# Value products of two key tiles run in one row on TensorE, in a two-layer attention and expert kernel

### What does this kernel compute?

```python
def _L0_attn_ref(x, Wqkv, Wo, bo):            # B, T, D, H = 8, 512, 256, 16
    q, k, v = jnp.split(x @ Wqkv, 3, axis=-1)
    ...
    q, k = apply_rope(q), apply_rope(k)
    q = q / jnp.sqrt(jnp.sum(q * q, axis=-1, keepdims=True) + 1e-06)
    k = k / jnp.sqrt(jnp.sum(k * k, axis=-1, keepdims=True) + 1e-06)
    attn = jnp.einsum('bthd,bshd->bhts', q, k) / math.sqrt(HD)
    attn = jax.nn.softmax(attn, axis=-1)
    out = jnp.einsum('bhts,bshd->bthd', attn, v).reshape(b, t, d)
    return out @ Wo + bo

def _L0_ffn_ref(x, ...):
    x = x + _msa(_layernorm(x, ln1_w, ln1_b), w_qkv, w_proj)   # second attention, without rope
    x = x + _moe_mlp(_layernorm(x, ln2_w, ln2_b), gate_w, gate_b, w1, w2)  # best of 8 experts
    return x

x = L0_attn_x
x = _layernorm(x + _L0_attn_ref(x, ...), axis=-1)
x = _layernorm(x + _L0_ffn_ref(x, ...), axis=-1)
```

### What does the change do?

`pv_quad` says which quads' value products TensorE issues in a quad of the stage, always after its second chunk. Before, it was one quad, two behind the scores. Now, for all batches but number 7 (`LAST_A`), nothing is issued in the even quads and two quads, three and two behind the scores, in the odd ones. Nothing else differs: the instructions are the same ones, and so are the buffers and the waits.

```diff
         def pv_quad(n, q):
 
-            projected, attended, finished = batches(n)
-            if q < 2:
-                return [] if finished is None else [(finished, QUADS - 2 + q)]
-            return [] if attended is None else [(attended, q - 2)]
+            _, attended, finished = batches(n)
+            b, at = (finished, QUADS - 2 + q) if q < 2 else (attended, q - 2)
+            if b is None:
+                return []
+            if b != LAST_A:
+                return [(b, at - 1), (b, at)] if at % 2 else []
+            return [(b, at)]
```

### What does the profiler show before the change?

The page is one execution under the profiler, slowest core; times in us unless marked ns, Lnnn a source line. Parts: engine busy times, 40 slices in busy tenths (PEclk is TensorE's granted clock), DMA queues, the critical chain, the costliest instruction groups (busy, mean ns, idle before and its releaser), DMA issues. The chain is left out here.

```text
span 1317.2 us, 19863 instructions
## 1 busy us (share of the span) xinstructions
PE 1210.1 (92%) x6662; PEld 618.6 (47%) x6662; DVE 844.1 (64%) x1944; ACT 881.5 (67%) x1570; POOL 275.7 (21%) x210
## 2 busy tenths in 40 slices
PE   4699999899999998999999999999785999999996
PEld 2233333233333332343434343434233899999995
DVE  5256577376564778888878788888773544444442
ACT  1488778678777666676766666766562567777775
POOL 3113222213211010121222222222121122221211
PEclk8799999899999999999999999999897999999998
DMA  5264242241344031214131313121749122112110
GB/s 167 71 163 106 92 147 87 86 145 61 116 144 144 17 112 51 87 42 109 40 113 50 113 49 113 50 88 59 230 147 277 40 72 57 57 50 61 53 50 5
DMA packets 102235, 122.54 MB, mean 93 GB/s; under 512 B 8882, under 2 KB 87986, under 8 KB 102131
## 3 DMA queue, kind: packets, MB, share of 16 engines
q1 hardware_dynamic: 79302, 89.12, 21.8%
q10 hardware_dynamic: 18400, 19.27, 4.9%
q0 software_dynamic: 4432, 12.87, 3.3%
HBM read 46.89 MB, written 24.27 MB: 54 GB/s over the span
## 5 line engine op out<-in xcount | busy, mean ns | idle before, releaser
L740 ACT ACTIVATE w_space<-bank 128x512 f32<-128x512 f32 x1024 | 552.1, 601 | 245.1 <-PE bank L510 232.3
L943 DVE TENSOR_REDUCE negm<-bank 128x1 f32<-128x512 f32 x512 | 329.4, 681 | 85.7 <-PE bank L545 85.1
L510 PE MATMUL bank<-w_space 96*128 96x512 bf16 (+1 forms) x1024 | 325.6, 383 | 38.0 <-DMA w_space<-work_space 14.2
L530 PE MATMUL bank<-w_space 128*32 128x512 f32 x2048 | 275.1, 609 | 3.1 <-DVE w_space L1099 3.1
L545 PE MATMUL bank<-w_space 96*128 96x512 bf16 x512 | 197.6, 386 | 12.9 <-DVE negm L943 11.1
L510 PEld LDWEIGHTS bank<-w_space 96*128 96x128 bf16 (+1 forms) x1024 | 91.5, 99 | 236.1 <-ACT w_space L740 139.6
L695 PE MATMUL bank<-w_space,work_space 128*128 x624 | 141.0, 379 | 0.0
L545 PEld LDWEIGHTS bank<-w_space 96*128 96x128 bf16 x512 | 49.6, 97 | 190.0 <-DVE negm L943 137.0
L576 PE MATMUL bank<-work_space,wqkv_sb 128*128 128x512 f32 x256 | 124.7, 612 | 7.3 <-DMA wqkv_sb<-in_w_qkv_dram 6.2
L1388 POOL TENSOR_TENSOR work_space<-w_space,work_space 128x1024 bf16<-128x1024 f32 x32 | 69.0, 2156 | 270.7 <-ACT work_space L783 161.8
L695 PEld LDWEIGHTS bank<-w_space,work_space 128*128 128x128 f32 x624 | 115.6, 190 | 14.1
(11 more groups left out here) (155 smaller groups left out, 1282.7 us busy)
## 6 DMA issues: line engine op xcount, KB each, us to landing
w_space<-work_space SPq DMA_DIRECT2D x372, 128.0 KB
w_space<-in_w_dram SPq DMA_DIRECT2D x14, 1024.0 KB, 15.1
work_space<-rows_dram SPq DMA_DIRECT2D x39, 256.5 KB, 2.6
work_space<-in_x_t_dram ACTq DMA_DIRECT2D x8, 512.0 KB, 3.6
work_space<-in_x_dram ACTq DMA_DIRECT2D x8, 512.0 KB, 4.6
x_dram<-xo SPq DMA_DIRECT2D x16, 256.0 KB, 4.6
h_dram<-row_sb SPq DMA_DIRECT2D x16, 256.0 KB, 3.9
work_space<-h_dram ACTq DMA_DIRECT2D x8, 512.0 KB, 3.9
```

The source lines that it names most:

```text
L510: nc.tensor.matmul(bank[:, :], k_stack[0:rows, b % 2, HEADS_AT_ONCE * g + j, kt * P:(kt + 1) * P], q_stack[0:rows, b % 2, HEADS_AT_ONCE * ...
L530: last = nc.tensor.matmul(pv_bank[VW * j:VW * (j + 1), :], v_aug[:, 1 - b % 2, at:at + VW], probs[:, q % PROBS, j, :], start=(kt == 0), st ...
L740: nc.scalar.activation(probs[:, q % PROBS, j, :], st_bank(b, c)[0][:, :], ACT.Exp, scale=SCALE).then_inc(exps, 1)
L943: ve.tensor_reduce(negm[:, c // TT, c % TT:c % TT + 1], mx_ring.bank(b, (g, c))[:, :], axis=AX.X, op=ALU.max, negate=True).then_inc(mx_rin ...
```

### How long did it take before?

| what | value |
|---|---|
| median of three runs | 1321.78 us (1318.96 to 1325.94) |
| profiled execution, its own time | 1318.96 us |
| its span | 1317.2 us |
| TensorE (PE) busy | 1210.1 us, 92% |
| TensorE weight loads (PEld) busy | 618.6 us, 47% |
| VectorE (DVE) busy | 844.1 us, 64% |
| ScalarE (ACT) busy | 881.5 us, 67% |
| GpSimd (POOL) busy | 275.7 us, 21% |
| L530, value products, PE | 2048 instructions, 275.1 us busy |

### What was predicted before the run?

TensorE was taken to bound both attention layers. Savings of 11 us less some 4 us of waits in the first, and 13 us less 12 in the second, summed to 8 us off: 1314 us, range 1298 to 1331.

### Faster or slower?

Change in run time: +3.4%.

The kernel became slower: 1367.99 us (median of four runs, 1362.88 to 1371.01) against 1322.12 us in runs beside them (1318.96 to 1325.94). The ratio is 1.034, with a 95% interval of 1.030 to 1.038.

What follows compares the result with a forecast made beforehand.

Steps and rivals of the forecast that it cites:

- A pair saves TensorE 0.2 us.: Two quads in a row: one entry (0.09 us) and an estimated 0.1 us of filling and draining go; at most 24 us.
- TensorE bounds both layers, since it is busy 94 and 97%.: Both attention layers: TensorE sets the pace, busy 94% of a stretch of the first and 97% of one of the second.
- The first layer keeps 7 of 11 us, as the projections spread the scores.: First layer: most of 56 pairs' 11 us is saved, less some 4 us of waits for exponentials.
- The second layer loses where the pair starves VectorE, 0.4 us a pair in half of the pairs, 12 us in all.: Second layer: starving hurts only where tasks are light, about half of 64 pairs; 13 us saved, 12 us given back.
- The waits between engines.: Waits counted: some 4 us for exponentials in the first layer, VectorE starved about 0.4 us a pair in the second.
- The clock.: Both attention layers: TensorE was read as running at full clock; no change of clock was counted.
- The strongest way to the other side: Second layer: VectorE sets most pairs' pace, 0.5 us lost in each of 64, 1338 us; slower by over 0.5%: chance 0.25.

### Why was the prediction wrong?

**The main cause.** The two kernels differ in where TensorE adds up the value products. Before, every quad (four heads against one tile of 128 keys) held one quad of them; with the change the even quads hold none and the odd ones two in a row. In the second layer TensorE's matmuls wait for memory banks that VectorE (which takes maxima) and ScalarE (which takes exponentials) empty, and the value products of the even quads had filled that waiting. The change put them elsewhere: in one such place about 1.1 us of work left an even quad, and the time went down by only 0.27 us, while the odd quad grew by 0.86 us. An ordinary stage of the second layer (one batch's attention) went from 68.4 to 74.9 us; the whole layer lost 51.9 us, and TensorE's idle time in it behind VectorE's maxima alone rose from 9.6 to 28.0 us. With VectorE's maxima at half length the change cost 27 us of the kernel instead of 46, and the second layer lost 31.3 us; with ScalarE's exponentials halved too it cost 12 us, and the second layer lost 24.9 us. So the consumers' pace is shown as the cause of about half of that layer's loss. The other half is read from the profiles alone, as waits that no length of a tile changes and a lower clock.

**The forecast.** It said 1314 us, 8 us faster, with 1298 to 1331 as the range. The kernel took 1368 us. Step by step:

- *A pair saves TensorE 0.2 us.* Held. The pair holds it for 1.86 us, against two quads of 1.00 and a second entry of 0.09, and pulling it apart cost the first layer 1.85 us a stage, 0.23 us a pair. With cheap consumers the first layer's stages fell from 48.33 to 47.02 us.
- *TensorE bounds both layers, since it is busy 94 and 97%.* This is the step that failed. It is true of the first layer before the change: eight scores, two quads of products and a projection there add up to 5.64 us by the distances between starts (8 times 0.217, 2 times 1.09, 1.72), and the measured interval is 5.65. In the second the busy share hid waiting, since a lone matmul counts 0.38 us where it costs 0.22. By the same distances the stage holds, as an estimate, about 63 us of TensorE's work (128 scores and maxima 27.8, products 17.4, projections 13.8, transposes and the rest about 4) and took 68.3, so 5 us a stage were waits already. The Trainium skill, Perfetto Trace Analysis, Identifying the Most-Contended Engine, says that matmul busy share is no good measure of how near TensorE is to its limit, because the instructions are pipelined. This case agrees: 97% busy stood beside 7 to 8% of waiting.
- *The first layer keeps 7 of 11 us, as the projections spread the scores.* Mis-sized. The waits of the scores for ScalarE took all of it: a stage stayed at 48.3 us. A run of five scores costs 1.29 us with exponentials of 604 ns and 1.09 us with exponentials of 386 ns.
- *The second layer loses where the pair starves VectorE, 0.4 us a pair in half of the pairs, 12 us in all.* Wrong place and size. The loss is in the quads left bare: with the pair broken up inside the odd quad and the even quads still bare, the kernel took 1382 us, not less than 1368.
- *The waits between engines.* The sum had no term for a wait that the products were covering. Once a stage a small transpose, NG0, needs a bank that VectorE empties. The time from the matmul ahead of it was 2.2 us with a quad of products in between and 2.2 us without, so those products had cost nothing there. This one uncovered wait and the clock behind it cost 2.3 to 4.0 us in batches 9 to 13.
- *The clock.* It was read as full and taken to stay so. TensorE spent 68 us of the second layer at 1.2 GHz, 10 before, worth up to 29 us. The Trainium skill, TensorE: Matmul & The Clock Gate, A second HAM failure mode, describes short idle times between groups of matmuls, as banks are cycled, that make the clock swing between its two levels. The trace agrees in kind: with one wait taken away by moving NG0 two chunks later, falls of the clock appeared at other waits, 58 us in all, and the kernel gained only 7.5 us of the 20 to 26 expected.

The strongest way to the other side named the right engine, VectorE setting the pace in most pairs of the second layer, and gave 1338 us, which lay outside the stated range. It had 0.5 us a pair; in 64 pairs that is 32 us and 1354, unless savings of some 16 us are set against it, which it did not say. In an ordinary stage (batch 12) the trace has 0.1 to 0.9 us in seven of the eight intervals and 3.3 in the one with NG0.

What stays open is how the 46 us divide. Profile by profile, the clock is worth at most 29 us of the second layer's 52. Two stages without any fall of the clock, with NG0 moved, would give 32 us to waits and leave 20 for the clock and NG0. Against the clock as the leading cause stands the kernel with the pairs pulled apart: its second layer spent 44 us at 1.2 GHz and not 68, and took 594.0 us for 591.2. No run fills the bare even quads with other work, which would test the cover directly. Open too is the idle time in batch 3 of the first layer that the profile puts down to issue: 4.8, 4.2 and 2.2 us in the three profiles without the change, and at most 2.0 us in the five with it.

### What carries over to other kernels?

Before moving work on the busiest engine together, ask what it covers where it stands. Here 1.1 us of work between producers of the same few banks was worth most of its own length in hidden waits, and a saving of a tenth of it did not pay for the move. Read a pipelined engine's load from the distances between starts, added up over an interval; where the sum falls short of the interval, the engine is not the only bound, whatever its busy share says. Look too at what ends the waits just behind the moved work, since a wait under cover becomes idle time, and in this kernel a lower clock of TensorE often came with it. And when an experiment is judged by the whole kernel's time, look at the parts: here a gain of 10.9 us in one layer hid a loss of 24.9 us in the other.

### What did the runs show of the hardware?

- Two quads of four float32 products, each head in 32 of the output's partitions, in a row: 1.86 us to the next start, against two times 1.00 apart plus 0.09 us for the second entry.
- The clock could fall around an idle time of TensorE well under 2 us. With 1.81 us idle ahead of NG0, in the changed kernel, it fell in all six stages, during the idle time or within 1.3 us of its end. With 1.09 us idle at the same place it fell in four of six stages with short maxima and in two of six with both consumers short, and with the 0.82 us of the kernel before in none of six. So the length of the one idle time does not settle it.
- Once down, the clock stayed at 1.2 GHz for about 7 us in the stage shown, although TensorE had work from 663 us on.
